# Where the softmax shifts of the first two groups are written, in a four-block transformer on eight cores

## The diff under test

For groups 0 and 1 of blocks 1 and 2 the shift no longer passes through `shift` and a DMA. Each of the four heads of a group has a row of its own among `q_ring`'s rows 0 to 3, and the keys' rows 0 to 3 hold ones for these heads. A head's tile of `q_ring` gets the turned maxima in its own row and zeros in the other three, by a multiplication with the identity's entries: four ScalarE activations for group 0, two VectorE products for group 1. To free rows 0 to 3 the parts of queries and keys move to other rows of eight. GpSimd clears the four rows after the scores of the two groups, for the next block. The loop's LEAD goes from 8 to 6, peaks are issued sooner by two more extra steps, the filler counts shrink, ScalarE loads its table for exponentials ahead, and the second chunk's values are stored after the second turn.

```diff
-PART_AT = (0, 4, 1)
+PART_AT = (4, 5, 6)
+DIRECT = 2
-LEAD = 8
+LEAD = 6
-EXTRA_AT = tuple(LEAD + n for n in (1, 5, 9, 13, 21, 29))
+EXTRA_AT = tuple(LEAD + n for n in (1, 3, 5, 7, 9, 13, 21, 29))
-WARM_SHIFT = 5
+WARM_SHIFT = 2
...
-    return next(...) if gg < 2 else GU * gg + 2
+    return next(...) if gg < DIRECT else GU * gg
...
         def v_bank(l, c):
-            return OB if c else PK[2] if l == 0 else W[1]
+            return PK[2] if c < 1 and l == 0 else W[1] if c == 0 else OB if l in (0, LAST) else W[0]
...
+                sp.dma_start(by_group(k_ring)[0:GH, 0:DIRECT], row_of_all(ONES, GH, DIRECT)).then_inc(S["ones_loaded"], 16)
...
+            def clear_shifts(l):
+
+                pool.wait_ge(S["scores_ready"], unit(l, DIRECT * GU - 1))
+                nothing = ident[0:GH, Q4:Q4 + GH * DIRECT].unsqueeze(2).broadcast_to([GH, GH * DIRECT, NC])
+                TT(q_ring[0:GH, 0, 0:GH * DIRECT, :], nothing, nothing, ALU.mult).then_inc(S["first_cleared"], 1)
...
                 split_weights(w_1, w1_hi, w1_lo, "ld_w1", 16 * (l + 1), "w1_split")
+                clear_shifts(l)
                 scale_mlp(l)
...
-                if u % GU == 0:
-                    pe.wait_ge(S["shift_set"], 16 * group(l, gg))
+                if gg < DIRECT and kt == 0:
+                    pe.wait_ge(S["first_shift"], 2 * direct(l, gg) - 1 + pair)
+                elif u % GU == 0:
+                    pe.wait_ge(S["shift_set"], 16 * kept(l, gg))
...
+            def set_first_shift(l):
+
+                act.wait_ge(S["shift_turned"], group(l, 0))
+                for n in range(2):
+                    for i in (2 * n, 2 * n + 1):
+                        last = A(q_ring[0:GH, 0, i, :], ps[0:GH, W[1], NC:2 * NC], ACT.Identity, scale=ident[0:GH, i:i + 1])
+                    last.then_inc(S["first_shift"], 1)
...
             def attention(l):
+
+                A(table[:], neg_half[:, 0:1], ACT.Exp)
...
-                    if s in TURN_AT:
+                    if s == TURN_AT[0]:
+                        set_first_shift(l)
+                    if s in TURN_AT[DIRECT:]:
                         keep_shift(l, TURN_AT.index(s))
...
+            def set_second_shift(l):
+
+                dve.wait_ge(S["shift_turned"], group(l, 1))
+                own_rows = slice(Q4, Q4 + GH)
+                row = ps[own_rows, W[1], NC:2 * NC].unsqueeze(1).broadcast_to([GH, 2, NC])
+                for n in range(2):
+                    own = ident[own_rows, Q4 + 2 * n:Q4 + 2 * n + 2].unsqueeze(2).broadcast_to([GH, 2, NC])
+                    TT(q_ring[0:GH, 0, GH + 2 * n:GH + 2 * n + 2, :], row, own, ALU.mult).then_inc(S["first_shift"], 1)
...
                     if s == V_AT:
                         split_q(l, 1)
+                    if s == TURN_AT[1]:
+                        set_second_shift(l)
                         store_values(l, 1)
```

More of the change, by code:

```diff
@@ L148, in turn_step @@
 def turn_step(gg):
-    return next(s for s in range(STEPS) if peaks_before(s + 1) > last_peak(gg) + LAG_TURN) if gg < 2 else GU * gg + 2
+    return next(s for s in range(STEPS) if peaks_before(s + 1) > last_peak(gg) + LAG_TURN) if gg < DIRECT else GU * gg
 TURN_AT = [turn_step(gg) for gg in range(2 * G)]
@@ L262, in blocks_kernel @@
         neg_part = sb("neg_part", [P, 2, G, CT, GH])
+        table = sb("table", [P, 1])
         shift = sb("shift", [P, NC], F32R)
@@ L285, in blocks_kernel @@
                  "s0_ready m0_ready e0_ready t0_ready ev0_ready o0_summed o0_ready r0_ready "
-                 "peak_ready max_cleared max_done max_joined shift_turned shift_kept shift_set scores_ready exp_done values_done out_taken "
+                 "peak_ready max_cleared max_done max_joined shift_turned first_shift first_cleared shift_kept shift_set scores_ready exp_done values_done out_taken "
                  "dtr_ready rec_cleared rec_ready rec_spread spread_ready out_normed out_joined guard_ready "
@@ L307, in group, with direct, kept @@
             return (l - 1) * 2 * G + gg + 1
+        def direct(l, gg):
+            return DIRECT * (l - 1) + gg + 1
+        def kept(l, gg):
+            return (2 * G - DIRECT) * (l - 1) + gg - DIRECT + 1
         def hidden_no(l, c, f):
@@ L464, in spread_shift @@
             def spread_shift(l, gg):
-                sp.wait_ge(S["shift_kept"], group(l, gg))
+                sp.wait_ge(S["shift_kept"], kept(l, gg))
                 c, g = gg // G, gg % G
@@ L512, in _ @@
                     for gg in range(2 * G):
-                        spread_shift(l, gg)
                         if gg == 0:
                             load_q(l, 1, (2,))
+                        if gg < DIRECT:
+                            sp.wait_ge(S["first_shift"], 2 * direct(l, gg))
+                        else:
+                            spread_shift(l, gg)
                         if gg < len(loads):
@@ L855, in early_peaks @@
                     pe.wait_ge(S["rings_cleared"], 16 * 2 * len(SPARE_ROWS))
+                    pe.wait_ge(S["ones_loaded"], 32)
+                    if l > 1:
+                        pe.wait_ge(S["first_cleared"], l - 1)
                 for _ in range(n):
@@ L870, in turn_shift @@
                     pe.wait_ge(S["max_done"], unit(l, last_peak(gg)))
-                if gg:
-                    pe.wait_ge(S["shift_kept"], group(l, gg - 1))
+                if 0 < gg <= DIRECT:
+                    pe.wait_ge(S["first_shift"], 2 * direct(l, gg - 1))
+                elif gg:
+                    pe.wait_ge(S["shift_kept"], kept(l, gg - 1))
                 spread = sum(at < TURN_AT[gg] for at in SPREAD_AT.values())
@@ L886, in turned_scores @@
                     pe.wait_ge(S["q_split"], seq(l, 1))
-                    pe.wait_ge(S["ones_loaded"], 16)
                 if u == PT // 2:
                     pe.wait_ge(q_loaded[1], 48 * l)
-                if u % GU == 0:
-                    pe.wait_ge(S["shift_set"], 16 * group(l, gg))
+                if gg < DIRECT and kt == 0:
+                    pe.wait_ge(S["first_shift"], 2 * direct(l, gg) - 1 + pair)
+                elif u % GU == 0:
+                    pe.wait_ge(S["shift_set"], 16 * kept(l, gg))
                 if u >= 2:
@@ L903, in values @@
                 pe.wait_ge(S["exp_done"], unit(l, u + 1))
-                if kt == 0 and gg == 0:
+                if kt == CT and gg == 0:
                     pe.wait_ge(S["v_stored"], seq(l, 1))
-                elif kt == 0:
+                elif kt == 0 and gg:
                     pe.wait_ge(S["out_taken"], group(l, gg - 1))
@@ L921, in turn_denominators @@
                 if l < LAST and gg in DTR_AT:
-                    pe.wait_ge(S["shift_kept"], group(l, sum(at < DTR_AT[gg] for at in TURN_AT) - 1))
+                    pe.wait_ge(S["shift_kept"], kept(l, sum(at < DTR_AT[gg] for at in TURN_AT) - 1))
                 for i in range(CT):
@@ L1039, in attention3 @@
                 pe.wait_ge(S["mask_loaded"], 16)
-                pe.wait_ge(S["ones_loaded"], 32)
+                pe.wait_ge(S["ones_loaded"], 48)
+                pe.wait_ge(S["first_cleared"], LAST - 1)
                 for s in range(U3 + LAG3T + 1):
@@ L1245, in out0 @@
                 A(va[:, c, 0:DT, :], ps[:, OB, :].rearrange("p (t n) -> p t n", t=DT), ACT.Identity).then_inc(S["o0_ready"], 1)
+            def set_first_shift(l):
[4 more added lines that the diff above has]
+                    last.then_inc(S["first_shift"], 1)
             def keep_shift(l, gg):
                 act.wait_ge(S["shift_turned"], group(l, gg))
-                if gg or l > 1:
-                    act.wait_ge(S["shift_set"], 16 * (group(l, gg) - 1))
+                if kept(l, gg) > 1:
+                    act.wait_ge(S["shift_set"], 16 * (kept(l, gg) - 1))
                 A(shift[kept_rows(gg), :], ps[kept_rows(gg), W[1], NC:2 * NC], ACT.Identity).then_inc(S["shift_kept"], 1)
```

## The program it belongs to

```python
# block 2 (block 1 alike, with 4 heads of keys and values shared by 16 of queries)
qkv = (x @ w_qkv + b_qkv) * gamma_qkv            # 16 heads of 16
attn = softmax(einsum('bqhd,bkhd->bhqk', q, k) * 16 ** -0.5)
out = einsum('bhqk,bkhd->bqhd', attn, v)
x = x + gamma1 * g_msa * (out @ w_proj + b_proj)
x = x + gamma2 * g_mlp * mlp(ln(x) * (1 + sc_mlp) + sh_mlp)
```

## The kernel as it stood

| what | value |
|---|---|
| median of 3 runs (lowest to highest) | 389.22 us (386.89 to 416.21) |
| profiled execution | 387.71 us, span 385.9 us on the slowest core |
| busy: TensorE, VectorE, ScalarE, GpSimd | 353.7, 261.0, 214.5, 161.8 us |
| granted TensorE clock of the cores | 0.986 to 0.999 |

### One profiled run, no edit

The page is one execution under the profiler, slowest core; times in us unless marked ns, Lnnn a source line. Parts: engine busy times, 40 slices in busy tenths (PEclk is TensorE's granted clock), DMA queues, the critical chain, the costliest instruction groups (busy, mean ns, idle before and its releaser), DMA issues. The chain is left out here.

```text
span 385.9 us, 7410 instructions; the slowest of 8 cores (381.5 to 385.9 us)
## 1 busy us (share of the span) xinstructions
PE 353.7 (92%) x2766; PEld 287.9 (75%) x2766; DVE 261.0 (68%) x615; ACT 214.5 (56%) x448; POOL 161.8 (42%) x250
## 2 busy tenths in 40 slices
PE   6797999898999999998998899999999998899986
PEld 6595868797876766597997777766699986555776
DVE  0664268856989875468577998875377539999542
ACT  4175243442575667664471676668745328889162
POOL 2299464500069104825120268007552246995020
PEclk9899999999999999999998999999999998999999
DMA  6999219954443100000076352000000296000000
GB/s 152 319 325 303 90 14 213 215 109 122 135 158 144 56 3 0 2 0 3 3 170 130 86 212 84 2 3 2 2 7 0 52 249 214 3 2 0 2 3 27
DMA packets 14376, 34.88 MB, mean 90 GB/s; under 512 B 1802, under 2 KB 10731, under 8 KB 12284
## 3 DMA queue, kind: packets, MB, share of 16 engines
q1 hardware_dynamic: 13716, 33.82, 31.9%
q10 hardware_dynamic: 624, 0.59, 0.7%
HBM read 26.60 MB, written 0.28 MB: 70 GB/s over the span
## 5 line engine op out<-in xcount | busy, mean ns | idle before, releaser
L1260 ACT ACTIVATE probsT<-ps 128x512 f32<-128x512 f32 x128 | 73.7, 600 | 36.6 <-PE ps L897 33.0
L536 POOL TENSOR_TENSOR rstd<-veps,neg_half 128x2 f32<-128x2 f32 x15 | 10.5, 703 | 134.2 <-DVE veps L1485 115.3
L897 PE MATMUL ps<-q_ring,k_ring 128*128 128x256 f32 x256 | 55.0, 298 | 2.1 <-ACT probsT L1260 1.8
L897 PEld LDWEIGHTS ps<-q_ring,k_ring 128*128 128x128 f32 x256 | 41.9, 189 | 13.1 <-ACT probsT L1260 7.3
L1616 DVE TENSOR_REDUCE neg_max<-ps 128x1 f32<-128x512 f32 x64 | 41.5, 683 | 9.9 <-PE ps L847 9.4
L566 POOL TENSOR_TENSOR w_lo<-w,w_hi 128x256 fp32r<-128x256 f32 x64 | 46.8, 765 | 0.0
L1606 DVE TENSOR_REDUCE neg_part<-ps 128x2 f32<-128x512 f32 x64 | 40.0, 682 | 6.5 <-PE ps L839 6.5
L1320 ACT ACTIVATE hid_hi<-ps,vec 128x256 fp32r<-128x256 f32 x56 | 26.6, 474 | 29.6 <-PE ps L1074 29.2
L1746 DVE TENSOR_TENSOR hid_lo<-ps,hid_hi 128x256 fp32r<-128x256 f32 x56 | 23.1, 420 | 21.4 <-ACT ps L1321 21.4
L693 PE MATMUL ps<-ones 128*128 128x128 f32 x230 | 34.3, 300 | 1.3 <-DVE msq L1791 1.3
L910 PE MATMUL ps<-probsT,v_aug 128*32 128x256 f32 x512 | 34.3, 385 | 0.0
(11 more groups left out here) (165 smaller groups left out, 835.2 us busy)
## 6 DMA issues: line engine op xcount, KB each, us to landing
w<-in_w SPq DMA_DIRECT2D x8, 1024.0 KB, 7.3
ada_rest<-in_ada_w SPq DMA_DIRECT2D x1, 3584.0 KB, 30.5
q_ring<-stage SPq DMA_DIRECT2D x14, 256.0 KB, 4.5
w_qkv<-in_wqkv SPq DMA_DIRECT2D x4, 768.0 KB, 8.4
k_ring<-stage SPq DMA_DIRECT2D x11, 256.0 KB, 4.0
q_ring<-zeros_ones SPq DMA_DIRECT2D x5, 512.0 KB, 10.1
k_ring<-zeros_ones SPq DMA_DIRECT2D x5, 512.0 KB, 19.9
rows<-in_rows SPq DMA_DIRECT2D x1, 1152.0 KB, 16.8
```

The costliest lines, as they stand in the source:

```text
L897: last = mm(ps[:, TS[u % 2], NC * j:NC * (j + 1)], k_ring[:, k_head(l, i), P * kt:P * (kt + 1)], q_ring[:, c, i, :], start=True, stop=True)
L1260: A(probsT[:, prob_tile(u), :], ps[:, TS[u % 2], :], ACT.Exp).then_inc(S["exp_done"], 1)
```

## Expected

VectorE was taken to bound the loops' starts up to the third turn, a nearly always busy TensorE the rest; 0.6 us in block 1 and 0.3 in block 2 on 388.0 gave 388.9 us, range 385.5 to 391.3.

## On the chip

New time over old: 1.0427, so slower.

The changed kernel takes 404.35 us (median of 5 runs, 401.42 to 407.29) against 388.11 us for the kernel before, measured beside it: a ratio of 1.0427, 95% interval 1.0386 to 1.0468. Its profiled execution took 401.42 us. The slowest core is number 2, with a span of 399.6 us; the median of the eight spans is 393.8 us, against 383.8 before. So the median core loses 10 us, and the slowest one 13.7 us in this execution (385.9 to 399.6). The ratios here compare executions in which no die ran at a lower clock than the other and none took over 1.5% more than the fastest of its kernel.

What follows compares the result with a forecast made beforehand.

Steps and rivals of the forecast that it cites:

- a slower start of the loops on VectorE: Blocks 1 and 2 up to the third turn: VectorE's two added products cost 1.2 to 1.3 us against 0.6 us idle.
- every rival that was named: Slower: half clock with the fillers gone, 397 us; faster: short VectorE products or TensorE's savings counting in full, 384 us.
- has room: GpSimd's clearing of four rows, about 6 us, fits, as GpSimd is busy only 16.64 of 43 us.
- from the third turn on both kernels issue the same sequence: Rest of the loop: TensorE is busy 42.04 of 43 us, so what is lost or won at that turn stays.
- the sum: 0.6 us in block 1 and 0.3 in block 2: 0.9 us added to 388.0, the middle of two earlier runs.
- The start of the loop: Blocks 1 and 2: block 1's first exponential comes 1.7 us earlier, but VectorE's added products undo this by the third turn.
- The third turn of block 1: Block 1, third group's maxima: some 0.6 us later, as VectorE adds 1.2 to 1.3 us against 0.6 us idle.
- the forecast was 0.3 us: Block 2's start: like block 1, but with a few more gaps to close, so 0.3 us later.
- the rival: Starts of both loops: missing fillers halve TensorE's clock over 14 us, some 4 us each, 397 us; slower by over 2% 0.03.

Runs made afterwards that it cites:

- the clear in eight: The changed kernel with GpSimd's single clearing product of 4x2048 cut into eight products of 4x256, same engine and place: 407.39 us, ratio 1.0483 to the kernel before.

## Review

### Why the prediction of 388.9 us was wrong

The forecast was no change, 0.9 us slower, by a slower start of the loops on VectorE. The kernel became 16.2 us slower, outside the range and past every rival that was named.

**The main cause is GpSimd's clear of four rows, and the step that failed is "has room".** The prediction judged the clear (about 6 us by its estimate, 3.59 us in the trace) by GpSimd's idle time, 16.64 of 43 us busy, and gave it no price. GpSimd has the time, but it is not alone where it reads and writes: a VectorE product of two operands in SBUF that comes beside it can be held until a GpSimd product ends, and behind the clear it was held on through three products of GpSimd's next work, the scaling of weights. With the clear done by a 32 KB DMA instead the kernel took 394.92 us, against 404.35, and with the same GpSimd product moved to a place with nothing behind it on GpSimd, over 5 us ahead of VectorE's next spreading, 394.45 us. So it is neither the instruction's own time nor its work, but its place: 9.4 to 9.9 us of the 16.2, or 2.7 to 3.0 of the 4.3% by ratios to the kernel before, measured beside each.

Where it lay, the VectorE product that spreads the reciprocals, usually 0.29 us, took 2.44 to 3.83 us on every core in block 1, right on TensorE's path. So a second step failed with it, that from the third turn on both kernels issue the same sequence and what is lost or won there stays: the stretch from the third to the fifth group's maxima took 17.1 us in place of 15.1, and 15.2 with the DMA. On one core in block 2 a join of maxima, usually 0.17 us, took 5.58 us, after which TensorE was granted 0.51 of its full clock from 239 to 246 us. Eight cores run the same kernel and the slowest is timed, so a wait that only one of them meets is paid in full: of the clear's 9.4 us the median core of the profiled execution paid 3.1 (393.8 us against 390.7), and in four of its five executions the slowest core stood 5.8 to 11.4 us above the median core, against 1.5 to 2.5 in three of four with the DMA. Such a core can come without the clear, as in the fourth with the DMA (401.28 us) and two of the five with the clear moved (400.4 and 401.09).

The trace of the kernel before had the sign. Beside the weight splitting on GpSimd, the join of 128x8 elements took 0.68 us (0.17 elsewhere) and the spreading 0.55 us (0.29 elsewhere), each ending just behind a GpSimd product, by 0.03 and 0.15 us:

```profile
115.19 5.62 POOL L566 TENSOR_TENSOR w_lo<-w,w_hi 128x256 fp32r<-128x256 f32 x8
...
116.21 0.55 DVE L1643 TENSOR_TENSOR rec_x<-rec 128x128 f32<-128x128 f32 x1
...
117.40 0.68 DVE L1611 TENSOR_TENSOR neg_max<-neg_part 128x8 f32<-128x8 f32 x1
```

The page "SBUF — State Buffer" of the Trainium skill, section "Who interferes with whom", says that a VectorE instruction with two SBUF inputs contends with a GpSimd instruction that reads SBUF, and not with one that only writes it. The section "Summary: rules for kernel authors" of that page of the Trainium skill adds that the second of the two to issue fully blocks until the first finishes. The trace agrees for the product (2.44 us in place of 0.29), but the wait went past the end of the clear and of two more GpSimd products, and the measurement decides. With the clear written as a memset, which reads nothing, the spreading still took 2.71 us, but it came after the memset's end, beside the scaling of weights. The one join that came during a memset took 0.67 us in place of 0.17, so whether a memset adds anything of its own is not settled.

**The second cause was left out of the sum: the parts moved to rows 4, 5 and 6.** The prediction has no term for that move. In the kernel before, that edit alone cost 1.06% (393.30 us), and rows 4, 0 and 5 cost nothing (0.9997). With all loads going into the same half of every eight rows the DMA engines moved 201 to 216 GB/s behind the first peak, where loads that alternate between the halves reached 285. The same page of the Trainium skill, section "Door 1: The DMA port swizzle", lets bits 2 to 4 and bit 6 of the partition choose one of 16 ports at 27.2 GB/s; an estimate from it gives 8 ports and 218 GB/s for any of rows 4 to 7 of every eight. The trace agrees behind the first peak (201 to 216), but not in that peak itself (362). The loads land later just where TensorE waits for them, at block 2's start 2.02 us in place of 0.99.

**The start of the loop was judged rightly in block 1, and too small in block 2.** The third turn of block 1 (TensorE's turning of the third group's maxima) was to come 0.6 us later, since VectorE is the limit up to there and gets two products of 0.6 us more; it came 0.6 us later (18.7 us after the first peak against 18.1), and those products took 1.28 us. In block 2 the forecast was 0.3 us. Beside the wait for the loads, the first to the third turn took 13.7 us with the clear by DMA, against 12.9 with the moved rows alone: 0.8 us. There, storing the values (1.5 us on VectorE) now stands behind the second turn, and in the changed kernel TensorE waits 1.69 us for VectorE after it (core 4). All that is left for the direct shifts and the earlier loop is the distance between these two kernels, 1.0158 against 1.0106, half a per cent, and their intervals overlap (1.0116 to 1.0199, 1.0056 to 1.0156).

**Of the named rivals, the clock did fall, but not as the rival had it.** The prediction let half the clock come from missing fillers over the 14 us at the start of both loops, for 397 us. In block 1 the granted clock from 93 to 107 us stayed at 1.00 on seven of eight cores, and was 0.88 on the other. In block 2 it was 0.81 on core 4 from 203 to 229 us, against 0.93 from 201 to 225 before. It was also 0.93 there with rows 4, 5 and 6 alone and all fillers in place, and with the clear by DMA and the few fillers of the changed kernel. But with the DMA three of eight cores fell a second time near 224 us, and with the rows alone none; on core 4 of the changed kernel that second fall came behind the wait of 1.69 us for VectorE. Whether missing fillers have a share in it was not tried. The mean granted clock of the kernel fell from 0.992 to 0.979; over 390 us that is 5 us at full clock, an estimate of the most that the clock can account for, and part of it follows from the waits above.

### What to carry to other kernels

An instruction that is handed to GpSimd is priced by what VectorE does beside it, not by GpSimd's idle time: look for VectorE products of two SBUF operands beside it and beside the GpSimd products that follow it without a pause, and move it to where there are none, or let a DMA do it. Loads that follow each other into rows of a ring should alternate between the lower and the upper four of every eight partitions; try the choice of rows by itself. And where VectorE bounds a loop's start, an earlier first step that is paid for with VectorE time is lost again before the loop settles.

### What the hardware did that was not expected

- Of VectorE's spreadings and joins, products of two SBUF operands, each that was held beside GpSimd, to 0.5 us or to 7, ended just behind the end of a GpSimd product: the spreading by 0.14 to 0.17 us, the join by 0.02 to 0.04, in all eight traces. The one exception is the join during a memset (0.67 us). What differs is how many ends it passed first. Behind the clear in one product it got in at the end of the third scaling product (5.8 us after the clear's start, on all eight cores in block 1), behind the clear in eight at the fifth (8.15 us).
- Reductions from PSUM went on at their usual time beside the clear (four in 2.48 us), where a product of two SBUF operands waited.
- With no clear near, GpSimd's uninterrupted products held one VectorE product for 7.17 us, past ten ends, until the row was over. With the clear by DMA the spreading took 0.29 us in the middle of the same scaling of weights. Why VectorE gets in at one end and not at another was not found.
